# Attention maxima as half-height products in pairs of chunks

## The edit

The products of the maxima take the high parts of the queries alone. DMAs on the sync queue copy a step's high queries to both halves of a new tile q_up (two slots). The differences of the keys are kept on partitions 0 to 63, the sums on 64 to 127, and a chunk's two products are 64 rows high, each on its own half of the array. Chunks come in pairs ahead of tiles 4, 6, 8 and 10; the differences now use two banks in turn (bank 3 is shared with the last tile's scores and the row), and a product waits for the readers of the chunk two before. The row's place and VectorE's low tiles move by a tile, and TensorE's loop is written once per batch.

```diff
-MAX_AT = [0, 1, 3, 4, 6, 7, 9, 10]
+PAIR_AT = [4, 6, 8, 10]
-ROW_AT = 3
+ROW_AT = 2
-LOW_DVE = [1, 4, 7, 10]
+LOW_DVE = [1, 4, 8, 11]
+        q_up = sb("q_up", [P, 2, QB], BF16)
...
+        def dif_bank(c):
+            return (6, ROW_BANK)[c % 2]
...
+            def queries_up(l):
+                sp.wait_ge(q_copy[l], H * TH)
+                for n in range(STEPS):
+                    if n >= 2:
+                        sp.wait_ge(sum_ready[l], (n - 1) * MN)
+                    for lo in (0, D):
+                        sp.dma_start(q_up[lo:lo + D, n % 2, :], q2[0:D, n * QB:n * QB + QB]).then_inc(d_q_up[n % 2], 16)
...
                 def step(it, more=True, last=False):      # ScalarE; VectorE in the same way
                     for t in range(LT):
-                        if t in MAX_AT and more:
-                            chunk(it + AHEAD, MAX_AT.index(t))
+                        if t in PAIR_AT and more:
+                            for n in range(2):
+                                c = 2 * PAIR_AT.index(t) + n
+                                chunk(it + AHEAD, c, at=dif_bank(c))
...
-                def max_chunks(it, c, first=False):
-                    for own in range(2):
-                        read, ready = ((dif_set, dif_ready), (mx_read, sum_ready))[own]
-                        at = first_banks(it, c)[own] if first else (6, dve_bank(c))[own]
-                        if not first:
-                            pe.wait_ge(read[l], it * MN + c - own)
-                        elif it * MN + c >= 3:
-                            pe.wait_ge(read[l], it * MN + c - 2)
-                        j = c // len(MCH)
-                        pe.matmul(psum[:, at, 0:MW], q1[:, ds(it * QB + j * P, P)],
-                                  (k_dif, k_sum)[own][:, ds(it // 8 * PK + MCH[c % len(MCH)], MW)],
-                                  start=True, stop=True).then_inc(ready[l], 1)
+                def max_chunks(it, b, slot, c, first=False):
+                    if not first:
+                        pe.wait_ge(dif_set[l], it * MN + c - 1)
+                        pe.wait_ge(mx_read[l], it * MN + c - 1)
+                        if c == 1:
+                            pe.wait_ge(row_set[l], it)
+                    elif it * MN + c >= 3:
+                        pe.wait_ge(dif_set[l], it * MN + c - 2)
+                        pe.wait_ge(mx_read[l], it * MN + c - 2)
+                    if c == 0:
+                        pe.wait_ge(d_q_up[slot], 16 * (l * STEPS + 2 - slot) + 16 * it)
+                    banks = first_banks(it, c) if first else (dif_bank(c), dve_bank(c))
+                    at, keys = c // len(MCH) * P, b * PK + MCH[c % len(MCH)]
+                    pe.matmul(psum[:, banks[0], 0:MW], q_up[0:D, slot, at:at + P], k_dif[0:D, keys:keys + MW],
+                              start=True, stop=True).then_inc(dif_ready[l], 1)
+                    pe.matmul(psum[:, banks[1], 0:MW], q_up[D:P, slot, at:at + P], k_sum[D:P, keys:keys + MW],
+                              start=True, stop=True).then_inc(sum_ready[l], 1)
...
+                        if t == LT - 1 and ahead < BATCH:
+                            pe.wait_ge(dif_set[l], (it + AHEAD) * MN + MN)
                         scores(it, t, first, last)
...
-                    nc.vector.tensor_tensor(dst[:, b * PK:b * PK + PK], one, other, op).then_inc(kp_set[l], 1)
+                    nc.vector.tensor_tensor(dst[rows, b * PK:b * PK + PK], one, other, op).then_inc(kp_set[l], 1)
```

More of the change, by code:

```diff
@@ L223, in build @@
         d_x, d_ctx, d_rope = sem("d_x"), sem("d_ctx"), sem("d_rope")
-        d_att = [[sem(f"d_att{l}_{n}") for n in range(6)] for l in range(2)]
+        d_q_up = [sem(f"d_q_up{n}") for n in range(2)]
+        d_att = [[sem(f"d_att{l}_{n}") for n in range(5)] for l in range(2)]
         d_ff0, d_rot, d_gate, d_up, d_down, d_route, d_out = (
@@ L327, in _ @@
             sp.dma_start(kvw[0], a["kv"]).then_inc(d_att[0][4], 16)
-            sp.dma_start(wos[0], a["wo"]).then_inc(d_att[0][5], 16)
+            sp.dma_start(wos[0], a["wo"]).then_inc(d_att[0][4], 16)
             sp.wait_ge(k_turned, len(KV_GROUPS))
@@ L332, in _ @@
                 sp.dma_start(w_f[n], ffn0_d[n]).then_inc(d_ff0, 16)
+            queries_up(0)
             sp.wait_ge(pv_done[0], STEPS * LT)
@@ L338, in _ @@
             sp.dma_start(kvw[1], a["kv"]).then_inc(d_att[1][4], 16)
-            sp.dma_start(wos[1], a["wo"]).then_inc(d_att[1][5], 16)
+            sp.dma_start(wos[1], a["wo"]).then_inc(d_att[1][4], 16)
             sp.dma_start(wq, a["wq"]).then_inc(d_att[1][3], 16)
@@ L349, in _ @@
                 sp.dma_start(gw_f[n], ffn1_d["gate"][:, n, :]).then_inc(d_gate, 16)
+            queries_up(1)
             sp.wait_ge(pv_done[1], STEPS * LT)
@@ L554, in max_row, with chunk @@
                     nc.scalar.activation(q2[D:V1, ds(it * QB, QB)], psum[D:V1, at, :], ACT.Copy).then_inc(row_set[l], 1)
-                def chunk(it, c, first=False, at=6):
+                def chunk(it, c, at, first=False):
                     act.wait_ge(dif_ready[l], it * MN + c + 1)
@@ L784, in prep_group @@
                     if g == 0:
-                        pe.wait_ge(d_att[l][4], 16)
-                        pe.wait_ge(d_att[l][5], 16)
+                        pe.wait_ge(d_att[l][4], 32)
                         if l == 1:
@@ L954, in values, with step @@
                     last.then_inc(pv_done[l], 1)
-                def step(it, first=False, more=True, last=False):
+                def step(it, b, k, first=False, last=False):
+                    ahead = b + (k + AHEAD) // 8
                     for t in range(LT):
-                        if t in MAX_AT and more:
-                            max_chunks(it + AHEAD, MAX_AT.index(t))
+                        if t in PAIR_AT and ahead < BATCH:
+                            for n in range(2):
+                                max_chunks(it + AHEAD, ahead, k % 2, 2 * PAIR_AT.index(t) + n)
+                        if t == LT - 1 and ahead < BATCH:
+                            pe.wait_ge(dif_set[l], (it + AHEAD) * MN + MN)
                         scores(it, t, first, last)
@@ L977, in attention @@
                             max_row(0, first=True, at=FIRST_ROW_BANK)
-                        max_chunks(n, c, first=True)
+                        max_chunks(n, 0, n % 2, c, first=True)
                 pe.wait_ge(mx_read[l], AHEAD * MN)
@@ L981, in attention @@
                 pe.wait_ge(row_set[l], 1)
[L982 to L989, removed]
+                for b in range(BATCH):
+                    if b == 0:
+                        step(0, 0, 0, first=True)
+                        step(1, 0, 1)
+                        pe.wait_ge(kp_set[l], 2 * BATCH)
+                    with pe.Fori(4 * b + (b == 0), 4 * b + 3) as pair:
+                        for k in range(2):
+                            step(pair * 2 + k, b, k)
+                    for k in range(6, 8):
+                        step(8 * b + k, b, k, last=8 * b + k == STEPS - 1)
                 for t in range(LT - LAG, LT):
@@ L1234, in key_pairs @@
                 def key_pairs(b, n):
-                    one, other = halves(b)
-                    dst, op = ((k_sum, ALU.add), (k_dif, ALU.subtract))[n]
-                    nc.vector.tensor_tensor(dst[:, b * PK:b * PK + PK], one, other, op).then_inc(kp_set[l], 1)
+                    rows, dst, op = ((slice(D, P), k_sum, ALU.add), (slice(0, D), k_dif, ALU.subtract))[n]
+                    one, other = (half[rows] for half in halves(b))
+                    nc.vector.tensor_tensor(dst[rows, b * PK:b * PK + PK], one, other, op).then_inc(kp_set[l], 1)
                 def low(it, n):
@@ L1263, in step @@
                             low(it, LOW_DVE.index(t - 1))
-                        if t in MAX_AT and more:
-                            chunk(it + AHEAD, MAX_AT.index(t), dve_bank(MAX_AT.index(t)))
+                        if t in PAIR_AT and more:
+                            for n in range(2):
+                                c = 2 * PAIR_AT.index(t) + n
+                                chunk(it + AHEAD, c, dve_bank(c))
                         if t == NEGATE_AT and more:
```

## The computation

```python
x = x + xattn0(layernorm(x), ctx, ...);  x = x + ffn0(layernorm(x), ...)
x = x + xattn1(layernorm(x), ctx, ...);  x = x + ffn1(layernorm(x), ...)

def xattn(hidden_q, kv_c, ...):          # 4 x 256 queries, 4 x 1601 keys, 16 heads
    ...                                  # q_r: (4, 16, 256, 64), k_r: (4, 16, 1601, 64)
    scores = einsum('bhsr,bhlr->bhsl', q_r, k_r)
    attn = softmax(scores, axis=-1)
    ctx_c = einsum('bhsl,bld->bhsd', attn, kv_rope)
    ...
```

## Where the time went without the edit

| what | value |
| --- | --- |
| median of 3 runs | 1458.78 us (1448.59 to 1459.02) |
| profiled execution, its own time | 1451.53 us |
| its span | 1449.4 us |
| PE busy | 1337.4 us (92%) |
| ACT busy | 1016.2 us (70%) |
| DVE busy | 935.0 us (65%) |
| POOL busy | 768.7 us (53%) |

### Profiler output for the unedited kernel

How to read it: one execution, slowest core, us unless ns; L and a number is a source line. 1 busy time by engine, 2 the same in 40 slices (tenths; PEclk the granted TensorE clock), 3 DMA queues, 4 the chain that set the end, 5 groups by cost and what they waited for, 6 DMA issues and landing times.

```text
span 1449.4 us, 47233 instructions
## 1 busy us (share of the span) xinstructions
PE 1337.4 (92%) x15534; PEld 870.7 (60%) x15788; DVE 935.0 (65%) x2668; ACT 1016.2 (70%) x1818; POOL 768.7 (53%) x709
## 2 busy tenths in 40 slices
PE   6998999999999998677998899999999999879998
PEld 6644666666666667344333566666666666745554
DVE  6678556556556556778987855555555555675565
ACT  2678888888888884453666888888888888631111
POOL 5154666666666672001886567667667667620000
PEclk9999999999999999889999999999999999979999
DMA  9200000000000005000001000000000000300000
GB/s 302 87 2 2 2 0 0 0 0 0 0 0 0 0 1 204 0 1 30 1 0 48 14 2 0 0 0 0 0 0 0 0 0 1 130 1 1 0 16 15
DMA packets 5887, 31.19 MB, mean 22 GB/s; under 512 B 841, under 2 KB 2889, under 8 KB 3529
## 3 DMA queue, kind: packets, MB, share of 16 engines
q1 hardware_dynamic: 5828, 30.35, 6.0%
HBM read 29.30 MB, written 1.05 MB: 21 GB/s over the span
## 4 chain that ended last, share of the span: by engine, by line
POOL 39%; PE 24%; issue 23%; DVE 7%; ACT 3%; POOLq 1%; DMA 1%; SPq 0%; DVEq 0%; ACTq 0%
POOL r_w L419 38%; PE psum L1096 2%; PE psum L1097 2%; PE psum L1095 2%; PE psum L829 1%; PE psum L831 1%; PE psum L830 1%; PE psum L1128 1%; PE psum L870 1%; POOLq L418 1%; PE psum L761 1%; PE psum L1131 1%; PE psum L1130 1%; DVE pr L1205 1%; PE psum L872 1%
## 5 line engine op out<-in xcount | busy, mean ns | idle before, releaser
L419 POOL TENSOR_TENSOR r_w<-pr 128x512 bf16<-128x512 f32 x512 | 540.9, 1058 | 290.1 <-ACT pr L572 277.2
L572 ACT ACTIVATE pr<-psum 128x512 f32<-128x512 f32 x768 | 456.8, 597 | 85.3 <-PE psum L931 54.8
L952 PE MATMUL psum<-v,r_w 128*128 (+2 forms) x3328 | 380.5, 192 | 0.0
L948 PE MATMUL psum<-v,pr 128*128 (+1 forms) x3072 | 355.6, 193 | 4.3 <-DVE r_ctx L1254 2.8
L950 PE MATMUL psum<-v,pr 128*128 (+1 forms) x3072 | 351.4, 193 | 0.0
L948 PEld LDWEIGHTS psum<-v,pr 128*128 128x128 bf16 x3072 | 288.5, 97 | 102.3 <-issue 37.3
L931 PE MATMUL psum<-r_q,k 65*128 (+2 forms) x832 | 316.9, 381 | 19.5 <-issue 9.3
L950 PEld LDWEIGHTS psum<-v,pr 128*128 128x128 bf16 x3072 | 283.4, 97 | 69.6
L952 PEld LDWEIGHTS psum<-v,r_w 128*128 128x128 bf16 (+1 forms) x3328 | 307.4, 98 | 0.0
L1223 DVE CUSTOM_DVE_ANT_0 r_w<-psum,r_w 128x401 bf16<-128x401 f32 x512 | 293.7, 577 | 0.4 <-issue 0.3
L561 ACT ACTIVATE r_w<-psum 128x401 bf16<-128x401 f32 x512 | 258.8, 508 | 14.9 <-PE psum L905 6.7
(11 more groups left out here) (263 smaller groups left out, 2249.7 us busy)
## 6 DMA issues: line engine op xcount, KB each, us to landing
r_q<-in_wq SPq DMA_DIRECT2D x2, 2048.0 KB, 21.5
r_q<-in_kcq SPq DMA_DIRECT2D x2, 1536.0 KB, 21.3
r_w<-in_ff SPq DMA_DIRECT2D x3, 1024.0 KB, 8.4
r_q<-in_down SPq DMA_DIRECT2D x2, 1088.0 KB, 11.9
r_w<-in_gate SPq DMA_DIRECT2D x2, 1056.0 KB, 6.3
r_q<-in_up SPq DMA_DIRECT2D x2, 1056.0 KB, 6.4
r_ctx<-in_wo SPq DMA_DIRECT2D x1, 2048.0 KB, 32.3
r_q<-in_wo SPq DMA_DIRECT2D x1, 2048.0 KB, 12.4
```

The source lines that it names most:

```text
L419: nc.gpsimd.tensor_tensor(exp_low[0:rows, slot, :], exp_f[slot][0:rows], exp_high[slot][0:rows], ALU.subtract).then_inc(low_pool[l], 1)
L572: nc.scalar.activation(exp_f[SLOT_OF[t]][0:ROWS[t]], psum[0:ROWS[t], BANK_OF[t], :], ACT.Exp).then_inc(exp_done[l], 1)
L948: pe.matmul(psum[:, 4, at:at + V1], high, vt[:, 0:V1], start=t == 0 and j == 0, stop=False, skip_group_check=True)
L952: last = pe.matmul(psum[:, 4, at:at + V1], low, vt[:, 0:V1], start=False, stop=t == LT - 1, skip_group_check=True)
```

## On the chip

The kernel now needs 0.6% less time.

| | before | after |
| --- | --- | --- |
| median of 5 runs | 1456.15 us (1448.59 to 1459.02) | 1445.35 us (1443.47 to 1451.72) |
| profiled execution, its own time | 1451.53 us | 1451.72 us |
| its span | 1449.4 us | 1449.7 us |

The ratio is 0.994 with a 95% interval of 0.991 to 0.997: faster, by about 11 us, where 49 to 52 had been forecast. What the steps do is the same in every step, and that is where the profiles are to be compared.

The account below looks back on a forecast made before the run. PE paced 13.7 us steps, ACT close behind; side-by-side products save PE 1.36 us, but ACT then limits crowded tiles: 13.0 to 12.6 us a step, 45 to 70 us over 64 steps, less a few: 1407 us, range 1375 to 1445.

Parts of the forecast that it names:

- the two products of a chunk run side by side: In the attention steps, a chunk's two products on separate array halves and banks overlap, saving PE 1.36 us a step.
- two tiles with a pair of chunks take TensorE 1.94 us: In crowded tiles of a step: two tiles at 0.8 us, 1.6 us together, plus 0.34 us for the pair.
- ScalarE limits the crowded tiles at 2.2 us: Two tiles with a pair cost ACT 2 x 0.6 + 2 x 0.5 us; four such stretches take 8.8 us a step.
- The base of the sum: Attention step before the change: 19 steps in a 260 us stretch, so 13.7 us each, with PE setting the pace.
- pairing would not save time by itself: Only implied, for the attention steps: the 1.36 us saved on PE came from the array halves, none from pairing.
- A few us go back: Attention's start waits for the query copies and a pair for VectorE's reader of the pair before: a few us lost.
- The rival that the prediction named: Products not side by side, pairs delaying PE 0.3 us a step: 1475 us; chance of slower by over 1% 0.06.
- a pair waits for VectorE's reader: In the steps, a pair waits for VectorE's reader of the pair before; counted within the few us going back.

## Afterwards

### Why the prediction was wrong

The change was forecast to save 49 to 52 us, to 1407 us; it saved 11, to 1445 us (ratio 0.994, 0.991 to 0.997). The main cause: in these traces TensorE stands still at the changes between 128-row and 64-row products, 0.09 us on the way in and 0.10 on the way out, and the sum had no term for it. Four tiny 64-row products a step added to the changed kernel made a step 13.98 us long, the same four on 128 rows 13.24 us, so a change of height and back costs 0.19 us. The changed kernel makes four such trips a step: 0.76 of the 1.36 us that running side by side was to save. The starts of the two attentions are a second part of the miss: they gave back about 16 us where a few had been allowed for.

- **That the two products of a chunk run side by side** was right. They start within 0.01 us of each other, and the next chunk follows 0.18 to 0.22 us later, 0.43 in a step's first pair, instead of 0.34.
- **That two tiles with a pair of chunks take TensorE 1.94 us** is the step that failed. It priced a pair at 0.34 us. From the last value product to the scores, a pair takes 0.57 us where it waits for nothing else, and 0.71 us with full-height products in the same places: 0.14 us saved by a pair, not the 0.34 that running side by side alone would save. Two tiles with a pair took 2.16 and 2.20 us. Ahead of a pair's first product and ahead of the scores behind the pair TensorE stands still, and there the weights are loaded when the product is due and not under the one before: about 0.09 us on the way in and 0.10 on the way out. Between the two products of a chunk, which go to different halves of the array, there is no such gap (0.01 us).
- **That ScalarE limits the crowded tiles at 2.2 us** came near the measured 2.16 to 2.20 us, and to 13.16 us a step where 13.0 were forecast, but by luck, for the wrong reason. With half of the magnitudes' columns left out, 1.0 us less of ScalarE's work a step, the step went from 13.16 to 13.11 us. Two magnitudes in a row took 0.90 us, not 1.0.
- **The base of the sum**, 13.7 us, was a count of steps in a stretch; the distance between row copies gives 13.59 us. So the forecast of a step was off by less than the forecast of the gain: 0.43 us saved, not 0.7 to 1.1.
- **That pairing would not save time by itself** was not said in so many words, but the sum took all of the gain from the array halves. That part held: with pairs of full-height products the kernel took 1456.4 us (ratio 1.001), and a step 13.54 us. The two parts need each other: half-height products spread singly over eight tiles took 1472.5 us (ratio 1.012), since eight trips of 0.19 us cost more than 1.36 us.
- **"A few us go back" at the starts** was too little. By the profiles, the 26 steady intervals between the row copies of each attention gave 11.3 and 11.9 us, together 23. Around them, up to the last row, 6.4 and 3.6 us were lost from ScalarE's first magnitude on, and 1.5 and 4.1 us ahead of it, where TensorE waits for the query copies (idle for 4.06 us where it was 2.61, and for 8.91 where it was 4.79; in the second attention the copies come behind the weight loads). That is 16 us given back, which leaves 7 by these profiles, against 11 by the medians. Outside of this the profile after is about 8 us longer still, 5.6 of them between the two attentions; whether any of that belongs to the change isn't shown. With the first copies sent early the kernel took 1441.8 us, 3.5 us less by the medians. The interval from the second row to the third grew from 14.9 us to 17.9 and 16.9: with pairs of full-height products it was 16.4 to 16.6 too, where TensorE waited up to 2.3 us for a low part of VectorE, which at that place makes the key pairs of the later batches as well; and the granted clock was 0.50 from 112 to 124 us where it had been 1.00 in the kernel before. How the 16 us divide between these wasn't measured further.

The rival that the prediction named, products that do not run side by side, was the wrong fear: they do, and the cost lies in getting there and back.

About 0.1 us of the step is still unaccounted for: 1.36 less 0.76 leaves 0.60, of which 0.38 arrived against full-height pairs, and the longer waits between the two chunks of a pair (0.43 and 0.22 us at the first and the third pair of a step, against 0.53 and 0.34 at full height) take about 0.12 more. The prediction feared that a pair waits for VectorE's reader; the longest of these waits is another. The differences of the second chunk in a step's first pair go to the bank of the row of maxima, and by the code they wait for ScalarE's copy of that row: they start at 280.37 us, 0.14 after the copy ends, and 0.14 after it with full-height products too.

### What to carry to other kernels

Count the changes of height before you count the columns. A half-height stretch pays only if what it saves by running side by side (here 0.17 us a chunk) is clearly more than one trip there and back (here 0.19 us), so gather as many such products in a row as the banks allow. Where busy time is near full, take the pace from the distances between starts, and look at which weight loads lie under a running product and which stand alone. Don't infer a limiting engine from two sums that come out alike; take work off it and see.

### What the runs showed of the hardware

A product on 65 rows, between products on 128, costs no break: its weights are loaded at 283.18, under the product that starts at 283.17. Sixty-four rows do, 0.19 us there and back. A tiny full-height product with weights of its own costs TensorE only about 0.03 us in such a stream (four of them lengthened the step by 0.08 us), so more weight loads as such were not the trouble. And with half-height products at the start of an attention the granted clock was 0.50 (112 to 116 us) even where TensorE had idled about as long ahead of them as in the kernel before (2.71 us against 2.61, with the first query copies sent early).
